# The first row-maximum piece of each attention step goes through a ScalarE copy into SBUF

**Profiler page.** The page is one execution under the profiler, slowest core; times in us unless marked ns, Lnnn a source line. Parts: engine busy times, 40 slices in busy tenths (PEclk is TensorE's granted clock), DMA queues, the critical chain, the costliest instruction groups (busy, mean ns, idle before and its releaser), DMA issues. The chain is left out here.

```text
span 4828.4 us, 60763 instructions
## 1 busy us (share of the span) xinstructions
PE 4411.3 (91%) x23704; PEld 2084.6 (43%) x23704; DVE 3411.1 (71%) x6121; ACT 2620.7 (54%) x3001; POOL 172.1 (4%) x180
## 2 busy tenths in 40 slices
PE   5899999879999897999988989969999996999998
PEld 2333333434444473444444446633333333444447
DVE  5699999558888555988852202349999955888864
ACT  2277777517777631777742211116777761677764
POOL 0000000000000101000010000010000011000002
PEclk8599999969999996999999999969999996999999
DMA  5400000150000005000000010070000006000001
GB/s 166 82 12 11 9 11 8 44 99 12 15 12 12 22 31 96 12 15 12 12 11 0 0 50 1 11 135 8 12 8 11 12 5 125 8 15 12 14 6 37
DMA packets 80384, 141.54 MB, mean 29 GB/s; under 512 B 16689, under 2 KB 34674, under 8 KB 77951
## 3 DMA queue, kind: packets, MB, share of 16 engines
q1 hardware_dynamic: 76116, 133.85, 12.0%
q10 hardware_dynamic: 3982, 3.80, 0.2%
HBM read 94.97 MB, written 42.64 MB: 28 GB/s over the span
## 5 line engine op out<-in xcount | busy, mean ns | idle before, releaser
L854 DVE TENSOR_REDUCE at_mpart<-at_mxp 128x1 f32<-128x512 f32 x4352 | 2715.7, 683 | 350.7 <-PE at_mxp L737 350.5
L826 ACT ACTIVATE at_probs<-at_scores 128x1024 f32<-128x1024 f32 (+1 forms) x2272 | 2199.0, 1021 | 805.8 <-PE at_scores L751 797.4
L737 PE MATMUL at_mxp<-kst,qst 49*128 49x512 f32 x4352 | 1779.5, 471 | 191.2 <-PEq L468 120.9
L737 PEld LDWEIGHTS at_mxp<-kst,qst 49*128 49x128 f32 x4352 | 749.5, 195 | 1511.0 <-DVE at_mpart L854 1247.5
L762 PE MATMUL at_acc<-at_probs,at_vst 128*32 128x512 f32 (+1 forms) x9088 | 1220.7, 609 | 3.2 <-ACT at_probs L826 2.8
L751 PE MATMUL at_scores<-qst,kst 51*128 51x512 f32 (+1 forms) x4544 | 1119.7, 431 | 13.5 <-ACT at_probs L826 13.1
L751 PEld LDWEIGHTS at_scores<-qst,kst 51*128 51x128 f32 (+1 forms) x4544 | 544.2, 185 | 172.6 <-ACT at_probs L826 113.0
L762 PEld LDWEIGHTS at_acc<-at_probs,at_vst 128*32 128x32 f32 (+1 forms) x9088 | 179.3, 108 | 276.1 <-issue 263.4
L1445 PE MATMUL ex_pu<-attn,ew_w 128*128 128x512 f32 x384 | 165.5, 592 | 0.0
L991 DVE RECIPROCAL op_rd<-op_po 128x16 f32<-128x16 f32 x80 | 18.7, 234 | 196.5 <-PE op_po L944 196.5
L818 ACT COPY at_vst<-at_scores 128x256 f32<-128x256 f32 (+1 forms) x71 | 26.5, 373 | 230.3 <-PE at_scores L770 230.3
(11 more groups left out here) (190 smaller groups left out, 3048.6 us busy)
## 6 DMA issues: line engine op xcount, KB each, us to landing
qst<-q_parts SPq DMA_DIRECT2D x480, 64.0 KB, 2.3
q_parts<-pj_parts SPq DMA_DIRECT2D x40, 512.0 KB, 3.8
k_parts<-pj_parts SPq DMA_DIRECT2D x34, 512.0 KB, 5.6
kst<-k_parts SPq DMA_DIRECT2D x72, 200.1 KB, 11.4
kst<-k_parts SPq DMA_DIRECT2D x48, 256.0 KB, 15.0
ew_w<-in_L_xcond_e_w SPq DMA_DIRECT2D x3, 1024.0 KB
qst<-m_scratch SPq DMA_DIRECT2D x160, 8.0 KB
x_sb<-in_x ACTq DMA_DIRECT2D x1, 2048.0 KB, 29.9
```

Of the source, the lines that this page charges most:

```text
L737: last = pe.matmul(mxp[:, n % 3, 0:width], qst[rows, u % QRING, i, qt * P:(qt + 1) * P], kst[rows, g, i, key:key + width], start=True, sto ...
L826: nc.scalar.activation(probs[0:r, G % 2, 2 * half:2 * half + 2, :], scores[0:r, 2 * half:2 * half + 2, :], ACT.Exp, scale=1.0 / DH ** 0.5) ...
L854: nc.vector.reduce_max(mpart[:, u % 2, e, i * QT + qt, part:part + 1], mxp[:, n % 3, 0:whole[part][1]], AX).then_inc(s_mt.sem, 1)
```

**Starting point.**

| | before |
|---|---|
| time, median of 3 runs | 4841.23 us (4838.47 to 4842.3) |
| profiled execution, own time | 4830.26 us |
| its span | 4828.4 us |
| mean granted TensorE clock | 0.932 |
| PE busy | 4411.3 us, 91% |
| DVE busy | 3411.1 us, 71% |
| ACT busy | 2620.7 us, 54% |

**Computes.**

```python
def _attn(q, k, v):                       # block 0; blocks 1 and 3 write out the same
    scale = 1.0 / math.sqrt(HEAD_DIM)     # HEAD_DIM = 16
    scores = jnp.einsum('bqhd,bkhd->bhqk', q, k) * scale
    w = jax.nn.softmax(scores, axis=-1)   # subtracts the row maximum over all keys
    out = jnp.einsum('bhqk,bkhd->bqhd', w, v)
```

**Modification.** For every step whose first piece is a full piece of 512 keys, ScalarE copies that piece from its PSUM bank into one SBUF tile `held`, ahead of the step's first exponential. VectorE takes the maximum of the piece from `held`. TensorE may reuse the bank as soon as the copy is done. The tile `mparts` for the turned maxima loses its second buffer, so that the turn of a unit waits until the store of the unit before is over. Pieces ahead of the first step, rests and turns are handled as before.

```diff
@@ -663,8 +663,8 @@
     kst, qst = operands
     s_k = [m.sig["k_in0"], m.sig["k_in1"]]
     s_q = [m.sig[f"q_in{i}"] for i in range(QRING)]
-    s_st, s_p, s_av, s_acc, s_mx, s_mt, s_nm, s_m1, s_ones, s_mo, s_mi, s_init = (
-        m.sig[n] for n in ("scores_ready", "probs_ready", "av_done", "acc_saved", "max_ready", "max_taken",
+    s_st, s_p, s_av, s_acc, s_mx, s_mt, s_mc, s_nm, s_m1, s_ones, s_mo, s_mi, s_init = (
+        m.sig[n] for n in ("scores_ready", "probs_ready", "av_done", "acc_saved", "max_ready", "max_taken", "max_held",
                            "maxes_ready", "m_part1", "ones_set", "m_out", "m_in", "constants"))
     s_pr, s_tk, s_vb = (m.sig[n] for n in ("proj_ready", "proj_taken", "v_biased"))
     KT = -(-nk // P)
@@ -675,6 +675,11 @@
     LEAD = 16
     FIRST = turns[0] + LEAD - TURN_AFTER
     PER_UNIT = starts[2] - starts[1]
+    first_of_step = [min(FIRST + G * PER_UNIT // KT, len(stream)) for G in range(NU * KT)]
+    copied = {}
+    for n in first_of_step:
+        if n < len(stream) and stream[n][0] == "part":
+            copied[n] = len(copied)
 
     with ExitStack() as ctx:
         m.uid += 1
@@ -684,7 +689,8 @@
         probs = sb("probs", [P, 2, HG, CH])
         mpart = sb("mpart", [P, 2, HALVES, HP * QT, NP])
         mmax = sb("mmax", [P, 2, HALVES, HP * QT])
-        mparts = sb("mparts", [items, 2, PARTS, P], F32R)
+        held = sb("held", [P, CH])
+        mparts = sb("mparts", [items, PARTS, P], F32R)
         scores = ctx.enter_context(nc.psum_tensor(f"at{m.uid}_scores", [P, 4, CH], F32))
         acc = ctx.enter_context(nc.psum_tensor(f"at{m.uid}_acc", [P, CH], F32))
         mxp = ctx.enter_context(nc.psum_tensor(f"at{m.uid}_mxp", [P, 3, CH], F32))
@@ -695,7 +701,7 @@
             def spread_max(U):
 
                 sp.wait_ge(s_mt.sem, s_mt.at(turns[U] + 1))
-                sp.dma_start(m.m_scratch[U % 2].rearrange("a i q -> i a q"), mparts[:, U % 2, :, :].bitcast(F32)
+                sp.dma_start(m.m_scratch[U % 2].rearrange("a i q -> i a q"), mparts[:, :, :].bitcast(F32)
                              ).then_inc(s_mo.sem, 16)
                 sp.wait_ge(s_mo.sem, s_mo.at(16 * (U + 1)))
                 for e in range(HALVES):
@@ -720,7 +726,10 @@
             def take_piece(n):
 
                 what, u, *at = stream[n]
-                pe.wait_ge(s_mt.sem, s_mt.at(n - 2))
+                if n - 3 in copied:
+                    pe.wait_ge(s_mc.sem, s_mc.at(copied[n - 3] + 1))
+                else:
+                    pe.wait_ge(s_mt.sem, s_mt.at(n - 2))
                 if what == "turn":
                     pe.wait_ge(s_nm.sem, s_nm.at(u + 1))
                     last = pe.transpose(mxp[0:items, n % 3, 0:P], mmax[:, u % 2, :, :].rearrange("p e n -> p (e n)"),
@@ -817,9 +826,19 @@
                 act.wait_ge(s_pr.sem, s_pr.at(t + 1))
                 nc.scalar.copy(vst[0:r, t, :, 0:DH], scores[0:r, t % 4, 0:D].rearrange("p (h e) -> p h e", e=DH)
                                ).then_inc(s_tk.sem, 1)
+            def hold_piece(n):
+                b = copied[n]
+                act.wait_ge(s_mx.sem, s_mx.at(n + 1))
+                if b:
+                    act.wait_ge(s_mt.sem, s_mt.at(order[b - 1] + 1))
+                nc.scalar.copy(held[:, :], mxp[:, n % 3, :]).then_inc(s_mc.sem, 1)
+
+            order = list(copied)
             for G in range(NU * KT):
                 U, s = divmod(G, KT)
                 r = tile_rows(nk, s)
+                if first_of_step[G] in copied:
+                    hold_piece(first_of_step[G])
                 act.wait_ge(s_av.sem, s_av.at(G - 1))
                 for half in range(2):
                     act.wait_ge(s_st.sem, s_st.at(2 * G + half + 1))
@@ -837,20 +856,25 @@
                 what, u, *at = stream[n]
                 if what == "turn":
                     dve.wait_ge(s_mx.sem, s_mx.at(n + 1))
-                    if u > 1:
-                        dve.wait_ge(s_mo.sem, s_mo.at(16 * (u - 1)))
-                    nc.vector.tensor_scalar(mparts[:, u % 2, 0, :], mxp[0:items, n % 3, 0:P], -1.0, None, ALU.mult
+                    dve.wait_ge(s_mo.sem, s_mo.at(16 * u))
+                    nc.vector.tensor_scalar(mparts[:, 0, :], mxp[0:items, n % 3, 0:P], -1.0, None, ALU.mult
                                             ).then_inc(s_m1.sem, 1)
                     dve.wait_ge(s_m1.sem, s_m1.at(u + 1))
-                    nc.vector.scalar_tensor_tensor(out=mparts[:, u % 2, 1, :], in0=mxp[0:items, n % 3, 0:P], scalar=-1.0,
-                                                   in1=mparts[:, u % 2, 0, :].bitcast(F32), op0=ALU.mult,
+                    nc.vector.scalar_tensor_tensor(out=mparts[:, 1, :], in0=mxp[0:items, n % 3, 0:P], scalar=-1.0,
+                                                   in1=mparts[:, 0, :].bitcast(F32), op0=ALU.mult,
                                                    op1=ALU.subtract).then_inc(s_mt.sem, 1)
                     continue
                 i, qt, part, e = at
                 if n == starts[u]:
                     dve.wait_ge(s_nm.sem, s_nm.at(u - 1))
-                dve.wait_ge(s_mx.sem, s_mx.at(n + 1))
-                if what == "part":
+                if n in copied:
+                    dve.wait_ge(s_mc.sem, s_mc.at(copied[n] + 1))
+                else:
+                    dve.wait_ge(s_mx.sem, s_mx.at(n + 1))
+                if n in copied:
+                    nc.vector.reduce_max(mpart[:, u % 2, e, i * QT + qt, part:part + 1], held[:, :],
+                                         AX).then_inc(s_mt.sem, 1)
+                elif what == "part":
                     nc.vector.reduce_max(mpart[:, u % 2, e, i * QT + qt, part:part + 1], mxp[:, n % 3, 0:whole[part][1]],
                                          AX).then_inc(s_mt.sem, 1)
                 else:
@@ -884,6 +908,7 @@
         s.advance(NU)
     for s in (s_mx, s_mt):
         s.advance(len(stream))
+    s_mc.advance(len(copied))
     s_init.advance(NCONST)
     s_ones.advance(1)
     s_mo.advance(16 * NU)
```

More of the change, by code:

```diff
@@ L1574 @@
 proj_taken rot_ready rot_taken feat_final part1 rest part2 parts_ready stored0 stored1 stored2 stored3
-constants k_in0 k_in1 q_in0 q_in1 q_in2 scores_ready probs_ready av_done acc_saved max_ready max_taken maxes_ready
+constants k_in0 k_in1 q_in0 q_in1 q_in2 scores_ready probs_ready av_done acc_saved max_ready max_taken max_held maxes_ready
 neg_ready m_part1 ones_set m_out m_in  v_biased rows_ready o_turned recip
```

**Outcome.** The edit cost 1.9% of the run time.

The changed kernel takes 4929.39 us (median of 4 runs, 4925.82 to 4939.55) against 4839.94 us before (median of 4): 1.0188 times the time, 95% interval 1.0176 to 1.0201. It is 89 us slower; forecast was 4853 us.

A forecast was written before the change was run, and what follows sets the result against it. It took a closed ring of TensorE, VectorE's first maximum and the bank the fourth piece reuses to set the 2.70 us step. A 68 us gain less losses of 48 and 32 gave 12 us slower: 4853 us, range 4790 to 4905.

The forecast's parts named there:

- The ordinary step: Full loop steps: the copy lets the fourth piece load up to 0.10 us earlier, 0.07 taken, 68 us gained in all.
- The five-piece step: Last step of each unit: fifth piece waits about 0.6 us longer for B's (the second piece's) bank, 48 us lost.
- the sum: Attention loop, gain less the two per-unit losses: 68 - 48 - 32 = -12, so about 12 us slower.
- The copy of the accumulator: Once per unit on ScalarE: no idle time left for it, next copy of A pushed by about 0.4 us, 32 us lost.

**Why the prediction was wrong.**

The prediction had the direction right and the size wrong: +12 us forecast, +89 measured, 4929 us outside its range of 4790 to 4905.

**The main cause.** A step of the attention loop multiplies four pieces of scores, and VectorE takes the maximum of each. Sending the first piece through ScalarE puts VectorE 0.63 us further behind TensorE in a ring of three PSUM banks. Ordinary steps gain, 2.70 to 2.60 us (-80.5 us in all). But at the end of a unit (16 or 13 steps) comes a step with a fifth piece, which must wait for the second piece's late maximum: 3.30 to 3.92 us (+43 us in 70 such steps). Behind 28 of these 70 steps TensorE's granted clock falls to 0.5; the time at this low clock in the attentions is 251 us instead of 35, which costs 72 us more than before. And once a unit comes the turn step, in which the maxima of a unit are turned, 2.55 to 3.27 us (+52 us). With the copy left out in just the two steps behind each turn, the second of which is the five-piece step, the kernel took 4830.6 us against 4839.2 before: five-piece step 3.30 us again, low clock 48 us, 99 us gone, the turn step as long as in the changed kernel. With nothing but some 0.96 us of extra VectorE work ahead of each five-piece step of the old kernel, that step took 3.87 us, low clock rose to 270 us and the time to 4966 us, against 4837 before. The first shows that the loss at the five-piece step and nearly all of the clock's go away with the copies in these two steps, the second that a late VectorE makes the clock fall without any copying: fully in the attentions over 1,601 keys (23 falls behind 42 five-piece steps, 16 in the changed kernel), in part over 2,048 keys (4 behind 28, against 12).

**The ordinary step: right, a little too careful.** The forecast let the fourth piece come 0.10 us earlier, since a 0.58 us copy replaces a 0.68 us maximum before the bank is free, and kept 0.07 of it. The trace has 2.70 to 2.60 us, all of it, with that piece released by the copy 1.17 us behind the first instead of 1.27. The number of steps was taken too high, 976 where 935 steps copy at all and 70 of those have five pieces.

**The five-piece step: right in its own length.** Forecast was 0.6 us for each of 80 units, the trace has 0.62 in 70 steps, 43 us where 48 were booked; the last units of an attention run out of pieces. What it did to the clock was not in the sum.

**The copy of the accumulator: too dear.** Forecast was 0.4 us a unit because ScalarE would have no room for it; the step behind it went from 2.69 to 2.81 us, +6.5 us over the run where 32 were booked, or some 15 us if the 0.10 that it fails to gain is counted too. ScalarE's load as such is free: with a copy of the same size from other data, and the maxima taken from PSUM, the kernel took 4840.7 us, 1.0001 times the time before.

**The turn step: the first step that failed.** The sum had no term for it, and its first piece is not copied. But VectorE takes the pieces in order. It came to the turn 1.06 us after its matmul instead of 0.49, still busy with the maxima that the copy of the step before had put off, and the fourth piece of the turn step, which waits for VectorE, came 0.57 us later behind the turn; the turn itself came 0.15 us later, as its bank held a piece whose maximum was late too. That is +0.72 us a unit, +52 us over the run. When ScalarE copied the turned maxima as well, the step shrank to 2.77 us and the kernel to 4863.8 us. A lag that was taken on in copied steps is handed back at the first step that isn't.

**The clock: the second that failed.** The forecast added up step lengths at full clock and had no term for the clock; the surplus is 72 us, the largest single loss. Without it the measured terms add up to about +20 us. That this is near the 12 us forecast is luck: the turn step's 52 us, which the sum lacked, were made up for by the ordinary steps (80.5 us gained, 68 booked) and by the two losses that were booked too high (43 and 6.5 us against 48 and 32). The mechanism showed at its strongest in the attentions over 1,601 keys, 56 to 77 us of low clock in each, against 29 and 32 in those over 2,048. The Trainium skill, page "TensorE: Matmul & The Clock Gate", section "A second HAM failure mode: psum-queue depth-cycling", tells of a kernel that cycles through PSUM banks and whose clock goes up and down because TensorE idles briefly between groups of matmuls; the trace here agrees in kind, with three cycled banks and 28 falls behind the step with the longest wait for one (TensorE idle 0.82 us for it in the first attention).

**What stays open.** How often the clock falls. Of 70 five-piece steps, 3.58 us brought no fall, 3.87 us with all else as before 27, 3.92 us together with a long turn step 28, 3.91 us with a turn step of 2.77 only 13, each counted in one execution. Over 2,048 keys it was 4 of 28 with the delay alone, 3 of 28 with copies and the shorter turn step, and 12 of 28 in the changed kernel. The long turn step may be what adds the rest there, but no run has both long steps without copies. Why some units see a fall and others with the same step times don't, no run shows either.

**What to carry to other kernels.**

A detour through another engine that frees a buffer earlier also makes the engine behind it start later. In a ring of few buffers, look beyond the steady step: go through the irregular steps of the loop (one more item, another kind of item) and ask of each which release it waits for and how late that now comes. The repair can be small: here the copies were worth 0.10 us a step as long as none was made between the step that lets VectorE catch up and the step that can't bear its lag. The gain can be small too: with the turn step still 0.7 us longer, the repaired kernel was 9 us faster than the one before the change, 0.2%.

Where TensorE runs at full clock with waits in between, price a longer wait by more than its length: read the granted clock of the stretch behind it, and look whether the kernel before already drops now and then.

**What the runs showed of the hardware.**

- TensorE's granted clock can fall from 1.0 to 0.5 (2.4 to 1.2 GHz) in a stream that is otherwise busy almost without a gap (22.20 of 22.30 us in a stretch at full clock): just ahead of two such falls TensorE was busy for 2.95 of 3.64 and for 3.34 of 3.87 us. It can stay there for some 10 us, though TensorE works without a gap in them; a step then takes 4.05 us instead of 2.60.
- A maximum over 128x512 in f32 takes VectorE the same from SBUF (0.686 us) as from PSUM (0.680), and ScalarE's copy of 512 columns takes less from PSUM (0.588) than from SBUF (0.62).
